# The softmax of a tanh attention: who shifts by the maximum, and who sums the rows

### What does this kernel compute?

```python
def _L1_attn_ref(inputs, Wt, Wx, bh, Wa, ba):
    q = jnp.einsum('bld,du->blu', inputs, Wt)
    k = jnp.einsum('bld,ud->blu', inputs, Wx)
    beta = jnp.tanh(q[:, :, None, :] + k[:, None, :, :] + bh)
    alpha = jnp.einsum('bqku,u->bqk', beta, Wa[:, 0]) + ba[0]
    a = jax.nn.softmax(alpha, axis=-1)
    c_r = jnp.einsum('bqk,bkd->bqd', a, inputs)
    return c_r
```

### What does the change do?

VectorE takes the maximum of the scores out of PSUM, adds the bias to it, and then, in two operations of 192 columns, writes the scores plus bias minus that maximum to AL; only after these does it signal `al_sb`. The semaphore `amax` is gone. ScalarE does one exponential of 384 columns with no bias and no accumulation, in place of two of 192 columns with both. VectorE sums the rows of the exponentials in an operation of its own before the reciprocal.

```diff
--- before.py
+++ after.py
@@ -96,7 +96,7 @@
             "xr", "rT_mm", "rT", "x_parts", "lg_mm", "lg_max", "lg_exp", "wp3", "wT_mm", "wT", "up0_mm", "up_mm", "silu", "bw", "hh",
             "dn_mm", "ym", "ymT_mm", "h2",
 
-            "z3", "aT_mm", "aT", "q_mm", "k_mm", "qp", "kb", "kp", "bld_mm", "tanh", "al_mm", "al_sb", "amax", "aexp", "pn",
+            "z3", "aT_mm", "aT", "q_mm", "k_mm", "qp", "kb", "kp", "bld_mm", "tanh", "al_mm", "al_sb", "aexp", "pn",
             "pt2_mm", "pt2", "c_mm", "h3",
 
             "z4", "fT_mm", "fT", "z_parts", "msum", "rl_mm", "rl_max", "rl_exp", "ld_mm", "r2max", "r2exp", "p_less", "e2exp",
@@ -469,11 +469,8 @@
                                      bias=c("bh")[0:3 * U]).then_inc(S["kb"], 1)
 
             def softmax_exp(b):
-                act.wait_ge(S["amax"], b + 1)
-                for k in range(2):
-                    last = nc.scalar.activation(AL[:, k, :], AL[:, k, :], ACT.Exp, bias=ast[:, k, 1:2],
-                                                accum_out=ast[:, k, 2:3])
-                last.then_inc(S["aexp"], 1)
+                act.wait_ge(S["al_sb"], b + 1)
+                nc.scalar.activation(AL, AL, ACT.Exp).then_inc(S["aexp"], 1)
 
             def tanhs(b):
                 for r in range(RND):
@@ -860,11 +857,14 @@
             def softmax(b):
 
                 dve.wait_ge(S["al_mm"], (b + 1) * RND // 2)
-                V_.tensor_scalar(AL, bank(6, 128, 2, N), c("ba"), None, ALU.add).then_inc(S["al_sb"], 1)
-                dve.wait_ge(S["al_sb"], b + 1)
-                link(V_.tensor_reduce(ast[:, :, 0], AL, axis=X, op=ALU.max))
-                V_.tensor_scalar(ast[:, :, 1], ast[:, :, 0], -1.0, None, ALU.mult).then_inc(S["amax"], 1)
+                al = bank(6, 128, 2, N)
+                link(V_.tensor_reduce(ast[:, :, 0], al, axis=X, op=ALU.max))
+                link(V_.tensor_scalar(ast[:, :, 1], ast[:, :, 0], c("ba"), None, ALU.add))
+                for k in range(2):
+                    last = V_.tensor_scalar(AL[:, k, :], al[:, k, :], c("ba"), ast[:, k, 1:2], ALU.add, ALU.subtract)
+                last.then_inc(S["al_sb"], 1)
                 dve.wait_ge(S["aexp"], b + 1)
+                link(V_.tensor_reduce(ast[:, :, 2], AL, axis=X, op=ALU.add))
                 link(V_.reciprocal(ast[:, :, 3], ast[:, :, 2]))
                 V_.tensor_tensor(AL, AL, bc(ast[:, :, 3], N), ALU.mult).then_inc(S["pn"], 1)
                 if b == B - 1:
```

### What does the profiler show before the change?

How to read it: one execution, slowest core, us unless ns; L and a number is a source line. 1 busy time by engine, 2 the same in 40 slices (tenths; PEclk the granted TensorE clock), 3 DMA queues, 4 the chain that set the end, 5 groups by cost and what they waited for, 6 DMA issues and landing times.

```text
span 467.5 us, 6809 instructions
## 1 busy us (share of the span) xinstructions
PE 345.0 (74%) x2591; PEld 206.4 (44%) x2591; DVE 237.6 (51%) x653; ACT 185.0 (40%) x379; POOL 95.6 (20%) x94
## 2 busy tenths in 40 slices
PE   0638529567574856989999996768989898865992
PEld 0217416356464644643444443524545454532561
DVE  0754642252636376864456694741242424368636
ACT  1012613023334143240222222149777878654640
POOL 8953187750202022000000021000010101010013
PEclk9957557875968585595999998659899989975997
DMA  8630000000000000000000000210000000000001
GB/s 216 180 82 1 1 0 0 1 1 1 0 0 0 0 2 0 1 0 1 0 2 0 0 0 1 26 27 1 0 3 1 1 0 2 1 1 1 0 1 34
DMA packets 9374, 6.93 MB, mean 15 GB/s; under 512 B 8114, under 2 KB 8245, under 8 KB 9091
## 3 DMA queue, kind: packets, MB, share of 16 engines
q1 hardware_dynamic: 7488, 4.74, 4.1%
q10 hardware_dynamic: 1379, 1.65, 1.6%
q0 software_dynamic: 480, 0.18, 0.3%
HBM read 6.06 MB, written 0.69 MB: 14 GB/s over the span
## 4 chain that ended last, share of the span: by engine, by line
PE 50%; DVE 22%; POOL 10%; ACT 10%; issue 5%; DMA 1%; POOLq 0%; SPq 0%; DVEq 0%; ACTq 0%
PE ps L232 45%; ACT SP_ L482 3%; PE ps L1128 3%; DVE SP_ L656 3%; ACT SP_ L412 2%; POOL rstd L301 2%; ACT SP_ L410 2%; POOL hid L290 2%; DVE stat L554 2%; DVE up_sb L641 1%; DVE nmx L649 1%; DVE mv L557 1%; DMA qrows<-qp 1%; DVE SP_ L655 1%; DVE Z L569 1%
## 5 line engine op out<-in xcount | busy, mean ns | idle before, releaser
L232 PE MATMUL ps<-xP,W 128*128 (+3 forms) x360 | 75.8, 360 | 5.9 <-ACT LQ_ L503 4.0
L482 ACT ACTIVATE SP_<-ps 128x1152 f32<-128x1152 f32 x64 | 68.4, 1129 | 23.6 <-PE ps L232 23.0
L298 POOL TENSOR_SCALAR rstd<-mv 96x4 f32<-96x4 f32 x20 | 7.6, 378 | 283.8 <-DVE mv L557 241.7
L232 PEld LDWEIGHTS ps<-xP,W 128*128 128x128 bf16 (+1 forms) x360 | 35.1, 107 | 37.8 <-issue 16.8
L232 PE MATMUL ps<-RH,LQ_ 102*128 102x384 bf16 x192 | 43.7, 357 | 10.0 <-DMA LQ_<-qrows 6.1
L436 ACT ACTIVATE up_sb<-ps 128x384 f32<-128x384 f32 (+1 forms) x44 | 21.5, 490 | 65.2 <-PE ps L232 64.6
L232 PE MATMUL ps<-SP_,c 128*32 128x192 f32 x768 | 41.2, 351 | 4.3 <-DVE headq L863 4.3
L232 PE MATMUL ps<-TB,headq 128*96 (+2 forms) x128 | 31.0, 387 | 7.3 <-POOL headq L328 5.7
L232 PEld LDWEIGHTS ps<-SP_,c 128*32 128x32 f32 x768 | 23.3, 115 | 19.2 <-issue 8.4
L232 PEld LDWEIGHTS ps<-RH,LQ_ 102*128 102x128 bf16 x192 | 16.0, 104 | 34.8 <-issue 15.1
L802 DVE TENSOR_TENSOR up_sb<-up_sb,ps 128x384 f32<-128x384 f32 (+1 forms) x33 | 18.2, 550 | 20.6 <-ACT up_sb L436 20.6
(11 more groups left out here) (256 smaller groups left out, 584.3 us busy)
## 6 DMA issues: line engine op xcount, KB each, us to landing
xP<-in_patches_dram SPq DMA_DIRECT2D x6, 256.0 KB, 8.3
c<-in_c_dram SPq DMA_DIRECT2D x1, 1195.0 KB, 16.6
w<-in_w_dram ACTq DMA_DIRECT2D x1, 1140.8 KB, 11.9
w<-in_w_dram SPq DMA_DIRECT2D x1, 936.2 KB, 7.1
out_dram<-Y SPq DMA_DIRECT2D x8, 48.0 KB, 1.6
qrows<-qp SPq DMA_DIRECT2D x2, 144.0 KB, 4.0
LQ_<-qrows SPq DMA_DIRECT2D x16, 18.0 KB
wpT<-in_wpatch_dram ACTq DMA_DIRECT2D x1, 192.0 KB
```

What stands on the lines that cost most here:

```text
L232: return nc.tensor.matmul(out_, lhsT, rhs, start=start, stop=stop, **k)
L482: nc.scalar.activation(TH[:, r % 4, :, :], ps[:, 3 * (r % 2):3 * (r % 2) + 3, 0:CW], ACT.Tanh).then_inc(S["tanh"], 1)
```

### How long did it take before?

| | |
|---|---|
| time, median of 3 executions | 461.45 us (459.53 to 472.66) |
| span of the profiled execution | 467.5 us |
| PE busy | 345.0 us (74%) |
| DVE busy | 237.6 us (51%) |
| ACT busy | 185.0 us (40%) |
| POOL busy | 95.6 us (20%) |
| chain that ended last | PE 50%, DVE 22%, POOL 10%, ACT 10%, issue 5% |
| tanh (L482) | x64, 68.4 us busy, 1129 ns each |

### What did the forecast say?

Two things were taken to count: how long VectorE holds the PSUM bank and how long ScalarE is away from its tanh. 3.0 - 1.0 + 0.4 = 2.4 us slower gave 463.8 us, range 460.5 to 467.5 us.

### Did it help?

New time over old: 1.0203, so slower.

The changed kernel took 475.75 us (median of 4 executions, 468.59 to 476.69) against 465.84 us (4 executions, 459.53 to 472.66) for the kernel before: a ratio of 1.0203, 95% interval 1.0108 to 1.0298. With 6 more executions it took 468.98 us (467.40 to 474.06), a ratio of 1.0139 (1.0053 to 1.0225). By these ratios it is slower by 1.4 to 2.0%, with intervals that reach from 0.5 to 3.0%. The ratios leave out executions more than 1.5% above the fastest of their kernel, and of 58 later executions of the kernel before (459.0 to 473.6 us, median 468.9, mean 467.7) more than half lie above that; over all its 10 executions the changed kernel has a mean of 471.6 us, which is 3.9 us above the mean of those 58. Among all executions of the second set's own call the difference is smaller still: medians of 468.98 us and, over 24 executions of the kernel before, 469.34 us; means of 469.9 and 467.8 us.

What follows compares the result with a forecast made beforehand.

Steps and rivals of the forecast that it cites:

- The hold in the late images: Softmax of images 2, 4 and 6: VectorE frees the PSUM bank 1.0 us later, costing 3.0 us in all.
- the clock: TensorE's contractions after longer waits: lower clock loses 2 us in each of three images, about 470 us; over 2% slower 0.04.
- ScalarE's saving: Images 0, 1, 3 and 5: shorter exponential, mostly offset by the later contraction; gain 4 x 0.25 = 1.0 us.
- The last softmax: Image 7, nothing hides it: VectorE adds row sum and second pass, ScalarE gives back 0.4 us; cost 0.4 us.

Runs made afterwards that it cites:

- VectorE's half of the change alone: The changed kernel, but ScalarE still does two exponentials of 192 columns with their sums and VectorE sums nothing: 469.83 us, ratio 1.0137.

### Why was the prediction wrong?

The forecast was 463.8 us, 2.4 us above the kernel before, within 460.5 to 467.5 us. The kernel took 475.75 us and, in a second set, 468.98 us. Of the 12 us between 463.8 and 475.75 us, 6.3 us are the base: the forecast started from three executions with a median of 461.45 us, while 58 later ones have a mean of 467.7 us. Another 4.1 us are the four executions behind 475.75 us, which lie that far above the mean of all ten (471.6 us). Both are scatter between executions. Only 1.5 us are the effect of the change, 3.9 us by the means in place of the 2.4 us forecast, and it is these that the steps below are about.

**Main cause.** VectorE now holds the scores' PSUM bank for 1.71 us in place of 0.61 before TensorE may write it again. In the three images where the layer norm makes VectorE late, TensorE's wait grew from 1.44 to 2.55 us. That costs 1.10 us each at equal clock, and TensorE's clock then fell to the lower level (1.2 of 2.4 GHz) each time, 1.41 us more. With the bank freed early, after one addition of 0.61 us, and the shift done from SBUF, the seven intervals of the tanh attention (from the start of one softmax to the next) took 77.76 us in place of 87.27. With a hold of 1.14 us in between, a late interval took 10.50 us at full clock, where the short hold gave 9.96 and the long one, with the clock kept up, 11.06. With VectorE's half of the change alone, the kernel took 469.83 us, like the changed one.

**The hold in the late images: right.** The forecast put the release 1.0 us later in these three images and 3.0 us in all on the path. The release came 1.10 us later. Measured at full clock in both kernels, from one of these softmaxes to the next: 9.96 to 11.06, 9.96 to 11.07 and 8.98 to 10.08 us, 3.3 us.

**The step that failed: the clock.** The forecast named a longer wait that keeps TensorE's clock low as the strongest way to a slower kernel (about 470 us, 2 us in each of three images), but left it out of the sum. In four profiles with 2.54 us waits (two of the changed kernel, one with VectorE's half alone, one of the changed kernel with matmuls nobody reads put elsewhere), all 12 such waits were followed by a granted clock of 0.75 to 0.86 over the interval. The 1.44 us waits (two profiles of the kernel before, one with the bank freed early, one of the kernel before with matmuls elsewhere) had it in 4 of 12, none of them behind the softmax of image 6, and waits of 1.97 us in 1 of 3. Matmuls nobody reads, put into the long waits, kept the clock at 1.00 and took 1.41 us off each; that is the price of one fall, where the forecast had named 2 us. So in these profiles the change turned a sometimes-paid 1.4 us into an always-paid one: three times against once on average, about 2.8 us, or 2.1 us if the kernel before is taken by its own two profiles alone (3 of 6). The Trainium skill's page "TensorE: Matmul & The Clock Gate", section "What's actually happening", says that throttled is the default and activity releases it. The profiles with matmuls in the waits agree: granted clock 1.00 in all six late intervals of the two kernels.

**ScalarE's saving: wrong sign.** The forecast took 0.25 us off images 0, 1, 3 and 5. For 1, 3 and 5 the intervals grew, from 12.79 to 13.00 us. One exponential does take 0.52 us in place of the 0.9 us the two cost, but the bank comes 0.7 us later there (the contraction starts 3.12 us after the one ahead of it, 360.40 to 363.52; before 2.42 us, 358.10 to 360.52). ScalarE then idles 0.56 us for the next build. I had put this delay at 0.4 us, against a slack of 0.48 us; that figure is the wait of a weight load, and TensorE's matmuls idled 0.11 us there and 0.36 us one build on. With the bank freed early the saving appears: 12.34 us, 0.45 below the kernel before.

**Image 0: a gain that was not forecast.** Its interval fell from 13.90 us (granted clock 0.88, in all four profiles that kept before's softmax) to 11.83 us at the full clock, 2.07 us. In the kernel before, TensorE waited 1.54 us in one piece for ScalarE, whose first exponential comes after a table load of 1.28 us, and a slow stretch followed. In the changed kernel the wait is split, 0.78 us for VectorE and 0.38 us for ScalarE. With VectorE's half of the change alone it was 12.11 us (waits of 0.63 and 0.65 us), with the bank freed early 11.83 us (one wait of 1.08 us), both at full clock.

```profile
327.44 0.66 PE L232 MATMUL ps<-RH,LQ_ 102*128 102x384 bf16 x3 [1.54 <-ACT SP_ L482]
...
330.12 2.15 PE L232 MATMUL ps<-SP_,c 128*32 128x192 f32 x24
...
321.35:335.25 13.90, 12.01 (x133) 6.33 (x132) 3.04 (x9) 10.56 (x14) 0.00 (x0) 0.88 0.01 1
```

These are lines of the kernel before: the wait, the slow contraction behind it (1.18 us at full clock), and the window of the interval; in the changed kernel:

```profile
324.34:336.17 11.83, 10.31 (x133) 5.89 (x132) 3.90 (x11) 10.04 (x11) 0.00 (x0) 1.00 0.01 1
```

No run put matmuls into the wait of 1.54 us, so that the clock fell for this wait is likely and not shown.

**The last softmax: right.** From the start of VectorE's part to the matmuls on the values it took 6.61 us in place of 6.24 (411.61 to 418.22 and 405.29 to 411.53), 0.37 us against a forecast of 0.4.

**The sum.** Between the profile of the changed kernel (87.27 us) and the kernel before with its late clock kept up (81.18 us): 3.3 for the hold, 0.6 for images 1, 3 and 5, 4.2 for the clock, less 2.1 for image 0, is 6.0 of the 6.1 us. Against a kernel before that pays the clock once in three it is some 4.6 us, beside the 3.9 us between the means of all executions.

What stays open is how large the loss is in time: 1.4% and 2.0% by the ratios of the two sets, 0.8% by the means of all executions, and nothing by the medians of one call (468.98 and 469.34 us). The executions scatter by more than the effect.

### What carries over to other kernels?

An operation that moves a result out of PSUM is also the release of the bank. Before merging arithmetic into it, ask who waits for the bank: what is saved on the reader's side counts only if the release is not later. Price a longer wait of TensorE at its length plus the chance that the clock falls, taken from neighbouring intervals of the same work at both clocks (here 9.96 and 11.38 us). Take more than three executions of a kernel whose granted clock differs from run to run before using their median as a base.

### What was unexpected of the hardware?

Identical code ahead of the change reached the first softmax at 314.24 to 324.35 us in eleven profiles, a scatter of 10 us, more than the 9.5 us by which freeing the bank early shortened the tanh attention. One place of it: from 72 us on, the four-microsecond window 76:80 had a granted clock of 0.98 in the profile of before and 0.50 in that of the changed kernel, and the same 24 matmuls (L232, `ps<-TB,w` 128x384) ended about 3 us apart. The Trainium skill's page "TensorE: Matmul & The Clock Gate", section "What's actually happening", says of the matmuls at a kernel's start that one kernel shows different numbers of slow ones from run to run. The scatter here is of that kind, 76 us behind the start.

A wait of 1.44 us, in the same place behind the same work, was followed by the lower clock in some executions and not in others (0.85 and 1.00 in one profile, in intervals that begin 24 us apart). I did not expect a wait that short to matter at all.
